# Graph layer on one core: one more column of edges off GpSimd's queue, four node chunks ahead of the edges, the last part pipelined by one

## The chip, the cores and the metric

The kernel runs on one core of a Trainium2 chip. The metric is the device time of one execution in microseconds, over every engine and every DMA. The engines are TensorE (PE; its weight loads are PEld), VectorE (DVE), ScalarE (ACT), GpSimd (POOL) and SyncE (SP); each works through its own instructions in order. A DMA that SyncE or ScalarE issues stands in that engine's queue (SPq, ACTq in the profile) among its other instructions.

## The reference

A layer of a graph network over N = 100,000 nodes of F = 32 values and E = 25,000 edges with H = 2 heads. The edges come sorted by their target node `dst`; `src` is random.

```python
h = jnp.maximum(_layernorm(x, axis=-1), 0.0)
...
en = (feat @ W2s + b2s).reshape(n, H, F)[src]
ev = (feat @ W2d + b2d).reshape(n, H, F)[dst]
e = leaky_relu(en + ev); e = sum(e * attn, axis=-1)
ee = exp(e - segment_max(e, dst)[dst])
alpha = ee / segment_sum(ee, dst)[dst]
msg = softmax(en * r_feat * alpha, axis=-1)
g_sum = sum(segment_sum(msg, dst, n), axis=1)
rst = (feat + g_sum) @ W1 + b1
return x + rst
```

Here `feat` is `h` and `r_feat` the edge attributes. (The lines are condensed from the reference.)

## The kernel before

**Nodes.** The 100,000 rows are worked in M = 13 chunks of up to 8,000 (125 partitions x 64 rows; the last chunk has 32). A chunk is loaded into one of three buffers `xm`, centred into `xcm` on VectorE (sum L1202, centring L1205), squared on ScalarE (L724), summed (L1208), its root taken on ScalarE (L729), inverted and scaled on VectorE (L1211, L1213). TensorE then turns it in units of four groups (L898), ScalarE takes the relu (L737), TensorE multiplies by W1 (L910, L911), and VectorE adds the result to x in place (L1221, `node_adds`), four units a chunk. `node_store` writes the chunk to the output, `node_load` fetches the next but two. MBEFORE = 3 chunks are done ahead of the edges, one after the other; each of the others goes with one edge group.

**Edges.** They lie on 128 partitions in C = 196 columns in two blocks (64 and 132 columns). For each column one row of x per partition has to be fetched for `src` and one for `dst`, into `ends`. Most of these are indirect DMAs on GpSimd (`gather`, L605), one per column and side, in column order. For the last SINGLE = 7 source columns and the short column 64, SyncE fetches instead, with one DMA per row, whose address it takes from a register (L559, L567); 32 registers are loaded at a time from the table `single_idx` (L554, L562). The table is made of `src_idx` on VectorE (`src_far`, L1129 to L1132), and ScalarE passes it through DRAM (L708 to L712). Edge work is done in NG = 13 groups of up to 16 columns: `edge_norm` on VectorE (L1248 to L1258) with a square (L837) and a root (L839) on ScalarE, transposes and products on TensorE, `edge_unit` and `edge_score` on VectorE. From group GA = 4 on, each group also carries one part of the last stage of the first block (`third(t)`), whose exponential is L789, whose flags are L783, and whose rows are added at L1438.

**Results.** The rows with the messages added are scattered over the output that the node stores have written. GpSimd does so by indirect DMA, one per column (`store_rows`, L664), after its last gather; SyncE stores STORED = 6 columns (L581) and the short column (L590) row by row, ScalarE ASTORED = 3 (L826). A row that goes nowhere is skipped. Before its stores SyncE waits for the table of row numbers `store_idx`, which ScalarE fetches after the relus of the last node chunk (L863), and for the landing of every node store:

```python
sp.wait_ge(s_row, 1)
sp.wait_ge(s_row_idx, 16)
for b in range(XB):
    sp.wait_ge(s_store[b], 32 * len(range(b, M, XB)))
```

After group 12 the eleven parts of the second block (12 columns each, `third(8)` to `third(18)`) follow one after the other, each in two units of 8 and 4 columns for TensorE, with ScalarE's row stores between its activations; then `fix(1)`. The order on every engine is the order of the loops written out for it.

## Time and profile before

| | |
|---|---|
| median of three runs | 726.92 us (726.88 to 728.28) |
| the profiled execution: its own time | 727.16 us |
| its span, first to last instruction | 725.5 us |
| granted TensorE clock over the span, mean | 0.695 |
| busy: POOL, DVE | 547.1 us (75%), 494.6 us (68%) |
| busy: PE, PEld, ACT | 306.9 us (42%), 248.8 us (34%), 182.8 us (25%) |
| DMA | 42.17 MB in 28,259 packets, mean 58 GB/s |

Busy time does not count the time in which an engine issues DMAs or loads registers, so a queue that does only this (SyncE's) has no row of its own in the table; its timeline has.

### The profile page before, as it was taken

Reading aid. Unit: us, or ns where it says so; the run is one execution under the profiler, and the core shown is the slowest. Engines: PE = TensorE matmul, PEld = TensorE weight load, DVE = VectorE, ACT = ScalarE, POOL = GpSimd, SP = SyncE. Lnnn points to the kernel's source line nnn. Section 1 sums busy time; section 2 is a strip of 40 time slices with the busy share of each in tenths; the row PEclk is TensorE's granted clock in tenths of the full one; section 3 lists DMA queues with packets and bytes.
Section 4 is the critical chain, followed back from the end, with each engine's and each line's share of the span. In section 5 each row is a group of like instructions: output and inputs, shape, how many; then the busy total and the mean of one; then the engine's idle time right before and its main releaser. Section 6 shows DMA issues by size and latency. Waiting matters only on the chain.

```text
span 725.5 us, 10314 instructions
## 1 busy us (share of the span) xinstructions
PE 306.9 (42%) x1873; PEld 248.8 (34%) x1873; DVE 494.6 (68%) x798; ACT 182.8 (25%) x278; POOL 547.1 (75%) x577
## 2 busy tenths in 40 slices
PE   0055258649543738383837271545112111113720
PEld 0055247448433636363626251433011111112610
DVE  6844588898968787878787574474875666766540
ACT  1212132232315242424242322132112121131110
POOL 6777777777777777777777777777777777777776
PEclk9986569789766978687969695767555555555555
DMA  5996552342314141414131211100000000000000
GB/s 81 280 185 106 129 131 67 76 126 45 97 14 126 16 126 15 127 15 126 16 98 15 70 18 38 15 13 8 9 9 10 14 14 12 13 13 13 14 13 11
DMA packets 28259, 42.17 MB, mean 58 GB/s; under 512 B 15419, under 2 KB 24686, under 8 KB 24938
## 3 DMA queue, kind: packets, MB, share of 16 engines
q10 hardware_dynamic: 5465, 22.80, 10.6%
q0 software_dynamic: 18272, 8.83, 8.6%
q1 hardware_dynamic: 4457, 9.88, 6.6%
q14 instruction: 50, 0.41, 0.2%
q8 instruction: 15, 0.25, 0.1%
HBM read 26.06 MB, written 16.04 MB: 58 GB/s over the span
## 4 chain that ended last, share of the span: by engine, by line
POOL 75%; issue 24%; DMA 0%; POOLq 0%
POOL ends L605 50%; POOL out_dram L664 25%; DMA src_idx<-in_src_dram 0%; POOLq L688 0%; POOLq L617 0%; POOLq L618 0%; POOLq L659 0%; POOLq L661 0%; POOLq L679 0%; POOLq L653 0%
## 5 line engine op out<-in xcount | busy, mean ns | idle before, releaser
L605 POOL DMA_INDIRECT ends<-in_x_dram,dst_idx x195 | 185.0, 949 | 59.4 <-issue 59.4
L664 POOL DMA_INDIRECT out_dram<-ends,scat_idx x186 | 181.4, 975 | 56.7 <-issue 56.7
L605 POOL DMA_INDIRECT ends<-in_x_dram,src_idx x188 | 178.0, 947 | 59.2 <-issue 57.0
L932 PE MATMUL ps_te<-ident,xce 128*128 128x128 f32 x98 | 27.5, 435 | 146.7 <-DVE xce L1258 131.2
L911 PE MATMUL ps_om<-w_blocks,htm 128*125 128x128 f32 x400 | 75.7, 316 | 0.0
L957 PE MATMUL ps_te<-ident,ends 128*128 128x128 f32 x49 | 15.7, 394 | 131.9 <-ACT ends L796 126.9
L1221 DVE TENSOR_TENSOR xm<-ps_om,xm 125x512 f32<-125x512 f32 x50 | 33.5, 687 | 54.6 <-PE ps_om L911 54.5
L932 PEld LDWEIGHTS ps_te<-ident,xce 128*128 128x128 f32 x98 | 17.5, 217 | 153.9 <-DVE xce L1258 133.6
L911 PEld LDWEIGHTS ps_om<-w_blocks,htm 128*125 128x125 f32 x400 | 64.6, 204 | 0.0
L898 PE MATMUL ps_tm<-ident,xcm 125*128 125x125 f32 x200 | 36.1, 310 | 60.2 <-DVE xcm L1213 49.2
L957 PEld LDWEIGHTS ps_te<-ident,ends 128*128 128x128 f32 x49 | 7.3, 189 | 136.0 <-ACT ends L796 129.4
L898 PEld LDWEIGHTS ps_tm<-ident,xcm 125*128 125x128 f32 x200 | 26.7, 162 | 64.7 <-DVE xcm L1213 26.5
L737 ACT ACTIVATE htm<-ps_tm 128x500 f32<-128x500 f32 x50 | 29.4, 588 | 76.9 <-PE ps_tm L898 76.9
L910 PE MATMUL ps_om<-bias_parts,ones 128*125 128x128 bf16 x200 | 46.0, 230 | 0.0
L999 PE MATMUL ps_s<-w2s_blocks,hte 128*128 128x256 f32 x98 | 39.6, 495 | 0.0
L1438 DVE TENSOR_TENSOR ends<-ps_b,ends 128x256 f32<-128x256 f32 (+1 forms) x30 | 11.2, 374 | 39.8 <-PE ps_b L964 39.8
L999 PE MATMUL ps_s<-w2d_blocks,hte 128*128 128x256 f32 x98 | 38.1, 479 | 0.0
L753 ACT ACTIVATE small_s<-ps_s 128x512 f32<-128x512 f32 (+1 forms) x25 | 14.7, 590 | 86.1 <-PE ps_s L999 86.1
L1208 DVE TENSOR_REDUCE varm<-sqm 125x64 f32<-125x2048 f32 (+1 forms) x13 | 28.6, 2203 | 10.4 <-ACT sqm L724 10.4
L724 ACT ACTIVATE sqm<-xcm 125x2048 f32<-125x2048 f32 (+1 forms) x13 | 24.0, 1845 | 44.2 <-DVE xcm L1205 44.2
L964 PE MATMUL ps_b<-w_blocks,ut 128*128 128x128 f32 x98 | 27.6, 415 | 13.4 <-ACT ut L802 13.4
L789 ACT ACTIVATE ends<-ends 128x768 f32<-128x768 f32 (+1 forms) x19 | 14.3, 753 | 70.8 <-DVE ends L1392 54.4
(215 smaller groups left out, 825.2 us busy)
## 6 DMA issues: line engine op xcount, KB each, us to landing
ends<-in_x_dram SPq DMA_DIRECT2D x976, 0.1 KB
out_dram<-ends SPq DMA_DIRECT2D x808, 0.1 KB
out_dram<-xm ACTq DMA_DIRECT2D x12, 896.0 KB
xm<-in_x_dram ACTq DMA_DIRECT2D x9, 896.0 KB
out_dram<-ends ACTq DMA_DIRECT2D x384, 0.1 KB
ends<-in_x_dram,dst_idx POOLq DMA_INDIRECT x195, 2.4
ends<-in_x_dram,src_idx POOLq DMA_INDIRECT x188, 2.4
out_dram<-ends,scat_idx POOLq DMA_INDIRECT x186, 2.1
```

What stands on the lines that cost most here:

```text
L605: nc.gpsimd.indirect_dma_start(ends[:, side, j, :], None, x, bass.IndirectOffsetOnAxis(ap=idx[:, j:j + 1], axis=0)).then_inc(done, 16)
L664: nc.gpsimd.indirect_dma_start(out, bass.IndirectOffsetOnAxis(ap=idx, axis=0), of, None, bounds_check=largest, oob_is_err=False).then_inc( ...
L724: nc.scalar.activation(sqm[:, 0:n, :], xcm[:, 0:n, :], ACT.Square).then_inc(s_msq, 1)
L737: nc.scalar.activation(htm[u % 2][:], ps_tm[:, 0:4 * PN], ACT.Relu).then_inc(s_htm, 1)
L898: t = nc.tensor.transpose(ps_tm[:, g * PN:(g + 1) * PN], flat(xcm[:, a:a + G, :]), ident[0:PN, 0:PN])
L910: nc.tensor.matmul(o, ones[:, 0:PN], biased("b1"), start=True, stop=False)
L911: mm = nc.tensor.matmul(o, htm[u % 2][:, g * PN:(g + 1) * PN], w1_blocks[:], start=False, stop=True)
L932: t = nc.tensor.transpose(ps_te[:, o * EP:(o + 1) * EP], flat(xce[:, side, c + a * G:c + (a + 1) * G, :]), ident[0:EP, 0:EP])
L964: mm = nc.tensor.matmul(ps_b[0:EP, a * G * F:(a + 1) * G * F], ut[:, a * EP:(a + 1) * EP], w1_blocks[:], start=True, stop=True)
L999: mm = nc.tensor.matmul(o, rows_t[a], w[:], start=False, stop=f == len(factors) - 1)
L1208: V.reduce_sum(varm[:, 0:n], sq, AX.X).then_inc(s_mvar, 1)
L1221: V.tensor_tensor(o, ps_om[u % 2][0:PN, :], o, ALU.add).then_inc(s_done, 1)
```

## The change

- Columns. SyncE fetches SINGLE = 6 source columns in place of 7, ScalarE the FETCHED = 3 before them, row by row as SyncE does (`rows_fetched`), so GpSimd gathers two source columns fewer. SyncE stores 7 columns in place of 6, ScalarE 3 as before, GpSimd one fewer.
- ScalarE issues its 384 fetches in the edge groups: 14 behind each group's square, 6 behind each relu of a node unit, what is left in group 10.
- The table for the fetches is loaded straight from the inputs by six DMAs on ScalarE's queue (`load_single`), ahead of the weights, and scaled in one instruction on VectorE.
- MBEFORE is 4, and these four chunks overlap: chunk m + 1 is summed and centred, into a second buffer in the room of later columns of `ends`, while chunk m is still in its units. GpSimd therefore waits, ahead of its first gather of the second block, until the transposes of the fourth chunk are done.
- In the edge groups ScalarE does a part's flags and exponential (`third_flags`, `third_exp`) ahead of the edges' root.
- The parts of the second block are pipelined by one: part t + 1 begins on VectorE before part t ends, and TensorE, ScalarE and VectorE take the 12 columns as one unit. ScalarE stores 32 rows beside each part.

Cut to its core:

```diff
-    SINGLE = 7
+    SINGLE = 6
     SINGLE0 = C - SINGLE
+
+    FETCHED = 3
+    FETCHED0 = SINGLE0 - FETCHED
     AT_ONCE = 32
-
-    STORED = 6
+    AT_FETCHED = 2 * SHORT + EP * SINGLE
+
+    STORED = 7
...
-    MBEFORE = 3
+    MBEFORE = 4
...
+        def centred(m):
+            return xcm_other if m < MBEFORE and m % 2 else xcm
...
+        def load_single(engine, src_of, dst_of, done):
+            def part(at, of, p0, p1, n, e, step):
+                engine.dma_start(single_idx[0:1, at:at + (p1 - p0) * n].rearrange("a (p c) -> a p c", c=n),
+                                 bass.AP(tensor=of.tensor, offset=of.offset + e, ap=[[0, 1], [step, p1 - p0], [1, n]]),
+                                 allow_slow_non_contiguous=True).then_inc(done, 16)
+
+            part(0, src_of, 0, SHORT, 1, EDGE0[1], CB)
...
-            sp.wait_ge(s_single_idx, 48)
+            sp.wait_ge(s_far, 2)
...
-                    if j == SHORT_COL or side == 0 and j >= SINGLE0:
+                    if j == SHORT_COL or side == 0 and j >= FETCHED0:
...
             for g, (c0, n) in enumerate(GROUPS):
                 if g == GA:
+
+                    pool.wait_ge(s_tm, sum(CHUNKS[(MBEFORE - 2) // 2 * 2 + 1]))
                     pool.wait_ge(s_src[1], 16 * IDX_DMAS[1])
...
-                    pool.wait_ge(s_row, FIRST3[t] + i + 1)
-                    for j in range(max(c0 + c, POOL0), c0 + c + m):
-                        if j == SHORT_COL:
-                            continue
-                        store_rows(scat_idx[:, j:j + 1], base[:, j, :], s_scat[t])
-                        scattered[t] += 1
+                pool.wait_ge(s_row, t + 1)
+                for j in range(max(c0, POOL0), c0 + n):
+                    if j == SHORT_COL:
+                        continue
+                    store_rows(scat_idx[:, j:j + 1], base[:, j, :], s_scat[t])
+                    scattered[t] += 1
...
             load_indices(act, 0, src_idx, src, s_src[0])
             load_indices(act, 1, src_idx, src, s_src[1])
+            load_single(act, src, dst, s_single_idx)
...
+            node_square(0)
             for m in range(MBEFORE):
-                node_square(m)
+                if m:
+                    first = CHUNKS[m - 1][0]
+                    node_relu(m - 1, units=(first + 1, first + 2))
                 node_sqrt(m)
                 if m:
+                    node_relu(m - 1, units=(first + 2, first + MU))
+                    if m - 2 + XB < M and m > 1:
+                        node_load(m - 2 + XB)
                     node_store(m - 1)
-                node_relu(m)
-                if m:
-                    node_load(m - 1 + XB)
+                if m + 1 < MBEFORE:
+                    node_square(m + 1)
+                    node_relu(m, units=(CHUNKS[m][0], CHUNKS[m][0] + 1))
+            node_relu(MBEFORE - 1)
+            node_load(MBEFORE - 2 + XB)
...
+            def rows_fetched():
+                act.wait_ge(s_far, 2)
+                for e0 in range(0, EP * FETCHED, AT_ONCE):
+                    e1 = min(e0 + AT_ONCE, EP * FETCHED)
+                    _, nodes = nc.values_load_multi_w_load_instructions(
+                        single_idx[0:1, AT_FETCHED + e0:AT_FETCHED + e1], engines=[mybir.EngineType.Activation],
+                        min_val=0, max_val=(N - 1) * ROW_BYTES, skip_runtime_bounds_check_because="src has nodes of x")
+                    for e, v in enumerate(nodes, e0):
+                        p, j = e // FETCHED, FETCHED0 + e % FETCHED
+                        act.dma_start(ends[p:p + 1, 0, j, :].bitcast(u8), x_bytes[ds(v, ROW_BYTES)]).then_inc(s_fetched, 16)
+                        yield
+
+            fetched = rows_fetched()
+
+            def fetch_some(n):
+                for _ in range(n):
+                    next(fetched, None)
...
+                fetch_some(14 if g < NG - 3 else EP * FETCHED)
+                if t is not None:
+                    third_flags(t)
+                    third_exp(t)
...
-                if t is not None:
-                    third_exp(t)
...
+                    third_turn(t)
                     third_rows(t)
...
-                    node_relu(m)
+                    node_relu(m, 6)
...
-            stored = rows_stored()
-            next(stored)
-            next(stored)
+            store_some(32)
...
+            third_flags(T0[1])
+            third_exp(T0[1])
             for t in range(T0[1], NG3):
-                if t == BORDER[1]:
+                if t == BORDER[0]:
                     act.wait_ge(s_bz, 1)
                     nc.scalar.activation(border_er, border_er, ACT.Exp).then_inc(s_bexp, 1)
-                third_exp(t, stored)
-                next(stored, None)
+                else:
+                    store_some(24)
+                third_turn(t)
+                store_some(2)
                 third_rows(t)
+                if t + 1 < NG3:
+                    third_flags(t + 1)
+                    store_some(6)
+                    third_exp(t + 1)
...
                 pe.wait_ge(s_runt, t + 1)
-                for i, (c, n) in enumerate(UNITS3[t]):
-                    q = FIRST3[t] + i
-                    if q:
-                        pe.wait_ge(s_ut, q)
-                    for a in range(n // G):
-                        mm = nc.tensor.transpose(ps_te[:, a * EP:(a + 1) * EP],
-                                                 flat(run_t[k][u % 2][:, c + a * G:c + (a + 1) * G, :]), ident[0:EP, 0:EP])
-                    mm.then_inc(s_tu, 1)
-                    pe.wait_ge(s_ut, q + 1)
-                    if q:
-                        pe.wait_ge(s_row, q)
-                    for a in range(n // G):
-                        mm = nc.tensor.matmul(ps_b[0:EP, a * G * F:(a + 1) * G * F], ut[:, a * EP:(a + 1) * EP],
-                                              w1_blocks[:], start=True, stop=True)
-                    mm.then_inc(s_ou, 1)
+                n = GROUPS3[t][1]
+                if t:
+                    pe.wait_ge(s_ut, t)
+                for a in range(n // G):
+                    mm = nc.tensor.transpose(ps_te[:, a * EP:(a + 1) * EP],
+                                             flat(run_t[k][u % 2][:, a * G:(a + 1) * G, :]), ident[0:EP, 0:EP])
+                mm.then_inc(s_tu, 1)
+                pe.wait_ge(s_ut, t + 1)
+                if t:
+                    pe.wait_ge(s_row, t)
+                for a in range(n // G):
+                    mm = nc.tensor.matmul(ps_b[0:EP, a * G * F:(a + 1) * G * F], ut[:, a * EP:(a + 1) * EP],
+                                          w1_blocks[:], start=True, stop=True)
+                mm.then_inc(s_ou, 1)
 
             def fix(k):
...
+
+            norm = node_norm(0)
+            next(norm)
+            next(norm)
             for m in range(MBEFORE):
-                for _ in node_norm(m):
+                adds = node_adds(m - 1) if m else iter(())
+                following = node_norm(m + 1) if m + 1 < MBEFORE else iter(range(2))
+                early = m + 1 < XB
+                if early:
+                    next(following)
+                next(adds, None)
+                next(adds, None)
+                next(norm)
+                next(norm)
+                for _ in adds:
                     pass
-                if m + 1 < MBEFORE:
-                    for _ in node_adds(m):
-                        pass
+                if not early:
+                    next(following)
+                next(following)
+                norm = following
...
+                if c0 + n > FETCHED0:
+                    dve.wait_ge(s_fetched, 16 * EP * FETCHED)
...
-                for i, (c, m) in enumerate(UNITS3[t]):
-                    dve.wait_ge(s_ou, FIRST3[t] + i + 1)
-                    o = flat(base[:, c0 + c:c0 + c + m, :])
-                    V.tensor_tensor(o, ps_b[0:EP, 0:m * F], o, ALU.add).then_inc(s_row, 1)
+                dve.wait_ge(s_ou, t + 1)
+                o = flat(base[:, cols, :])
+                V.tensor_tensor(o, ps_b[0:EP, 0:n * F], o, ALU.add).then_inc(s_row, 1)
...
+
+            group = third(T0[1])
+            next(group)
             for t in range(T0[1], NG3):
                 if t == BORDER[0]:
                     border_products()
                 if t == BORDER[1]:
                     border_weights()
-                for _ in third(t):
-                    pass
+                next(group)
+                following = third(t + 1) if t + 1 < NG3 else iter(range(4))
+                next(following)
+                next(group)
+                next(group)
+                group = following
```

How the order moves on VectorE ahead of the edges, from the second node chunk to the first edge sum (`xm` is the node buffer and takes the adds, `xcm` the centred rows, `varm` the sums of squares, `ps_few<-xm` the chunk's sum, `stdm` the root). Before:

```order
L1202 TENSOR_REDUCE ps_few<-xm 125x64 [waits s_load1]
L1205 SCALAR_TENSOR_TENSOR xcm<-ps_few,xm 125x2048 [waits s_msum]
L1208 TENSOR_REDUCE varm<-sqm 125x64 [waits s_msq]
L1211 RECIPROCAL ps_few<-stdm 125x64 [waits s_mstd]
L1213 TENSOR_TENSOR xcm<-xcm,ps_few 125x2048 [waits s_mrstd]
L1221 TENSOR_TENSOR xm<-ps_om,xm 125x512 [waits s_om] x4
L1202 TENSOR_REDUCE ps_few<-xm 125x64 [waits s_load2]
L1205 SCALAR_TENSOR_TENSOR xcm<-ps_few,xm 125x2048 [waits s_msum]
L1208 TENSOR_REDUCE varm<-sqm 125x64 [waits s_msq]
L1211 RECIPROCAL ps_few<-stdm 125x64 [waits s_mstd]
L1213 TENSOR_TENSOR xcm<-xcm,ps_few 125x2048 [waits s_mrstd]
L1221 TENSOR_TENSOR xm<-ps_om,xm 125x512 [waits s_om] x2
```

And now, from the first two adds of the second chunk to the last adds ahead of the edges:

```order
L1296 TENSOR_TENSOR xm<-ps_om,xm 125x512 [waits s_om] x2
L1281 TENSOR_REDUCE varm<-sqm 125x64 [waits s_msq]
L1286 RECIPROCAL ps_few<-stdm 125x64 [waits s_mnorm,s_mstd]
L1288 TENSOR_TENSOR xcm<-xcm,ps_few 125x2048 [waits s_mrstd]
L1296 TENSOR_TENSOR xm<-ps_om,xm 125x512 [waits s_om] x2
L1275 TENSOR_REDUCE ps_few<-xm 125x64 [waits s_mcent,s_load0]
L1278 SCALAR_TENSOR_TENSOR ends<-ps_few,xm 125x2048 [waits s_msum]
L1296 TENSOR_TENSOR xm<-ps_om,xm 125x512 [waits s_om] x2
L1281 TENSOR_REDUCE varm<-sqm 125x64 [waits s_msq]
L1286 RECIPROCAL ps_few<-stdm 125x64 [waits s_mnorm,s_mstd]
L1288 TENSOR_TENSOR ends<-ends,ps_few 125x2048 [waits s_mrstd]
L1296 TENSOR_TENSOR xm<-ps_om,xm 125x512 [waits s_om] x4
```

The adds of a chunk now stand on both sides of the next chunk's scaling; chunks alternate between `xcm` and `ends`; the last row holds two adds of the third chunk and two of the fourth.

ScalarE in edge group 5 (`sqe` the squares, `stde` the root, `cont_f` the flags, `ends<-ends` the exponential, `hte` the relu of the turned edge rows). Before, from its square on:

```order
L837 ACTIVATE sqe<-xce 128x1024 [waits s_ecent]
L839 ACTIVATE stde<-vare,eps 128x32 [waits s_evar]
L528 DMA out_dram<-xm 112x2048 [waits s_done]
L528 DMA out_dram<-xm 13x2048
L724 ACTIVATE sqm<-xcm 125x2048 [waits s_mcent]
L783 ACTIVATE cont_f<-cont_in 128x256
L789 ACT_TABLE_LOAD
L789 ACTIVATE ends<-ends 128x512 [waits s_z]
L745 ACTIVATE hte<-ps_te 128x512 [waits s_b,s_te]
L729 ACT_TABLE_LOAD
L729 ACTIVATE stdm<-varm,eps 125x64 [waits s_mvar]
L745 ACTIVATE hte<-ps_te 128x512 [waits s_b,s_te]
```

And now, behind the square and the first two of its fetches:

```order
L879 TENSOR_LOAD single_idx
L884 DMA ends<-in_x_dram 1x128 x12
L821 ACTIVATE cont_f<-cont_in 128x256
L829 ACT_TABLE_LOAD
L829 ACTIVATE ends<-ends 128x512 [waits s_z]
L906 ACT_TABLE_LOAD
L906 ACTIVATE stde<-vare,eps 128x32 [waits s_evar]
L559 DMA out_dram<-xm 112x2048 [waits s_done]
L559 DMA out_dram<-xm 13x2048
L752 ACTIVATE sqm<-xcm 125x2048 [waits s_mcent]
L775 ACTIVATE hte<-ps_te 128x512 [waits s_b,s_te]
L757 ACTIVATE stdm<-varm,eps 125x64 [waits s_mvar]
```

Fourteen fetches and one register load have come between the square and the root, and the flags and the exponential with its table load have moved ahead of the root; the nodes' root (`stdm`) has no table load any more.

## Rows read from the trace of the kernel before

**Rows 1.** The page: the span, and the chain that ended last, by engine and by line

```profile
span 725.5 us, 10314 instructions
...
POOL 75%; issue 24%; DMA 0%; POOLq 0%
...
POOL ends L605 50%; POOL out_dram L664 25%; DMA src_idx<-in_src_dram 0%; POOLq L688 0%; POOLq L617 0%; POOLq L618 0%; POOLq L659 0%; POOLq L661 0%; POOLq L679 0%; POOLq L653 0%
```

**Rows 2.** The page's groups: POOL's two gathers and its row stores; busy us, mean ns, idle

```profile
L605 POOL DMA_INDIRECT ends<-in_x_dram,dst_idx x195 | 185.0, 949 | 59.4 <-issue 59.4
...
L664 POOL DMA_INDIRECT out_dram<-ends,scat_idx x186 | 181.4, 975 | 56.7 <-issue 56.7
...
L605 POOL DMA_INDIRECT ends<-in_x_dram,src_idx x188 | 178.0, 947 | 59.2 <-issue 57.0
```

**Rows 3.** Timeline of POOL, first gather and last store: start us, us, what [idle before]

```profile
3.77 1.12 POOL L605 DMA_INDIRECT ends<-in_x_dram,src_idx  x1 [2.17 <-DMA src_idx<-in_src_dram]
...
722.96 0.97 POOL L664 DMA_INDIRECT out_dram<-fix_rows,fix_idx  x1 [0.30 <-issue]
```

**Rows 4.** Timeline of SyncE's DMA queue, its row fetches and row stores

```profile
75.94 379.55 SPq L567 DMA_DIRECT2D ends<-in_x_dram  x896
457.82 241.86 SPq L581 DMA_DIRECT2D out_dram<-ends  x768
701.86 12.01 SPq L590 DMA_DIRECT2D out_dram<-ends  x40
```

**Rows 5.** Timeline of VectorE, its last instruction

```profile
704.47 0.19 DVE L1451 TENSOR_TENSOR fix_rows<-ps_tm,fix_base 128x32 f32<-128x32 f32 x1 [0.72 <-PE ps_tm L976]
```

**Rows 6.** SyncE's queue: one batch in its timeline; lines 567 and 562, ns min/median/max

```profile
379.96 2.16 SPq L567 DMA_DIRECT2D ends<-in_x_dram  x7
...
L567 SPq DMA_DIRECT2D ends<-in_x_dram x896: 227/228/1433, 75.9 to 455.3; - x180
...
L562 SPq TENSOR_LOAD <-single_idx x28: 2117/2126/4196, 73.7 to 442.6; - x28
```

**Rows 7.** Timeline of ScalarE's DMA queue: table of rows, last node store

```profile
430.67 0.23 ACTq L863 DMA_DIRECT2D sqm<-scat_rows  x1
434.01 0.78 ACTq L528 DMA_DIRECT2D out_dram<-xm  x2
```

**Rows 8.** Timeline of VectorE ahead of the edges: two node chunks, first edge sum

```profile
28.23 2.29 DVE L1205 SCALAR_TENSOR_TENSOR xcm<-ps_few,xm 125x2048 f32<-125x2048 f32 x1
...
55.78 2.29 DVE L1208 TENSOR_REDUCE varm<-sqm 125x64 f32<-125x2048 f32 x1 [1.97 <-ACT sqm L724]
59.08 2.29 DVE L1213 TENSOR_TENSOR xcm<-xcm,ps_few 125x2048 f32<-125x2048 f32 x1
...
69.08 0.69 DVE L1221 TENSOR_TENSOR xm<-ps_om,xm 125x512 f32<-125x512 f32 x1 [1.53 <-PE ps_om L911]
...
93.59 1.22 DVE L1248 TENSOR_REDUCE ps_few<-ends 128x32 f32<-128x1024 f32 x1
```

**Rows 9.** Timeline of ScalarE: first two relus of the second node chunk

```profile
62.55 0.59 ACT L737 ACTIVATE htm<-ps_tm 128x500 f32<-128x500 f32 x1 [4.10 <-PE ps_tm L898]
64.33 0.59 ACT L737 ACTIVATE htm<-ps_tm 128x500 f32<-128x500 f32 x1 [1.19 <-PE ps_tm L898]
```

**Rows 10.** Timeline of VectorE: the edge sums of groups 8 and 9

```profile
362.92 1.23 DVE L1248 TENSOR_REDUCE ps_few<-ends 128x32 f32<-128x1024 f32 x1
...
403.28 1.23 DVE L1248 TENSOR_REDUCE ps_few<-ends 128x32 f32<-128x1024 f32 x1 [4.83 <-DMA ends<-in_x_dram,dst_idx]
```

**Rows 11.** Group 5: ScalarE's square and root, VectorE's reciprocal of that root

```profile
257.65 1.06 ACT L837 ACTIVATE sqe<-xce 128x1024 f32<-128x1024 f32 x1 [2.10 <-DVE xce L1250]
...
263.49 0.32 ACT L839 ACTIVATE stde<-vare,eps 128x32 f32<-128x32 f32 x1 [4.77 <-DVE vare L1253]
...
265.56 0.35 DVE L1256 RECIPROCAL ps_few<-stde 128x32 f32<-128x32 f32 x1
```

**Rows 12.** Timeline of SyncE's queue while ScalarE also stores rows

```profile
559.86 39.27 SPq L581 DMA_DIRECT2D out_dram<-ends  x121
```

126 lines of the change are left out of this document (69 added, 57 removed).

## The prediction

> **What bounds the kernel now.** I read the page's chain first: 75% of the span is POOL's indirect DMAs and 24% is the 0.30 us of issue ahead of each, with nothing else in it [rows 1]. The groups by line say what these are: 383 gathers at about 948 ns and 186 stores at 975 ns, so 1.25 and 1.275 us apiece with their issue [rows 2]. POOL's timeline runs from 3.77 us to 723.93 us without a gap longer than that issue, and the span ends 1.6 us later [rows 3]. So POOL is the bound, and whoever would shorten the kernel must take DMAs from it. The next question is who is second. The timeline of SyncE's queue shows it: row by row it fetches until 455.5, stores from 457.82, and its last DMA ends at 713.87 [rows 4]; VectorE ends at 704.66 [rows 5]. SyncE therefore has only 10 us to spare, and it is a serial queue: a fetch takes 228 ns, and seven stand in 2.16 us, so (2.16 - 0.23)/6 = 0.32 us from one start to the next; 32 of them need a register load of 2.13 us first [rows 6]. Over the whole stretch that is 379.55/896 = 0.424 us a fetch and 241.86/768 = 0.315 us a store (stores to nowhere are skipped and shorter) [rows 4, 6].
>
> **POOL.** One more source column leaves POOL for SyncE and ScalarE together (6 + 3 fetched for 7), in fact two (columns from C-9 on instead of C-7), and one stored column (7 + 3 for 6 + 3). That is 2 x 1.25 + 1 x 1.275 = 3.8 us less, and POOL would end the span at 721.7. Its new wait ahead of the second block, for the transposes of the fourth node chunk, costs nothing: POOL gets there after 128 gathers, at 3.77 + 128 x 1.25 = 164, and those transposes are issued near 105 (below). If this cover were gone, every microsecond of it would be a microsecond of the kernel.
>
> **SyncE, its length.** One fetched column fewer: 128 x 0.424 = 54 us. It also starts its fetches some 3 us sooner, as the numbers no longer pass through DRAM, so it is through near 398. One stored column more: 128 x 0.315 = 40.3 us, so the 896 stores take 282.2 us where 768 took 241.86.
>
> **SyncE, its start.** The sum of 54 and 40 looks like a gain. But the stores do not follow the fetches at once; they wait for the table of rows (issued by ScalarE behind the last node chunk) and for the landing of the last node store, because both write the output. Before, these were issued at 430.67 and 434.01, well ahead of the 455.5 at which SyncE was through: hidden [rows 7]. Now SyncE is through at 398 and this becomes the wait that ends last. So when does the last node chunk leave? It is one edge group earlier (group 8 in place of 9), and the group starts later. Step by step:
>
> (a) Ahead of the edges. Before, three chunks at (93.59 - 28.23)/3 = 21.8 us each bring the first edge sum to 93.59 [rows 8]. Now there are four, overlapped. The first chunk is centred at 28.23 + 2.29 = 30.5; I add 1.5 us for six index loads ahead of the weights on ScalarE's queue and a longer conversion on VectorE (an estimate from half a microsecond for each DMA issue). Then, in the order that now stands: sum 2.3, squares' sum 2.3, root and reciprocal 1.0, scaling 2.3 and centring 2.3 bring the second chunk's centring to 42.2. From one centring to the next it is: square 2.0, first relu to the end of the second add 7.2 (62.55 to 69.77), squares' sum to scaling 5.6 (55.78 to 61.37), two adds 2.3, centring 2.3, in all 19.4 [rows 8, 9]. That gives 61.6 for the third; the fourth needs its sum behind the adds (2.3) and a load that is issued late (3, an estimate): 86.3. From there 2.0 + 7.2 + 5.6 to its scaling and 8.4 (61.37 to 69.77) to its second add: the first edge sum at 109.5, 16 us later than before. Bounds: 103, if VectorE's work hides more of PE's, and 115.4, which is 93.59 + 21.8 with no overlap at all.
>
> (b) Eight edge groups. From group 0 to group 8 it took 362.92 - 93.59 = 269.3 us, and only at group 9 did VectorE wait for a gather, so this is the compute's own pace [rows 8, 10]. Into each of these groups ScalarE now puts 14 fetches behind the square and 24 behind the relus, by SyncE's price 38 x 0.32 = 12.2 us and 1.2 register loads of 2.1 [rows 6]. How much of these 14.7 us is on the path? Not the 14 by themselves: from the square (257.65) to the root (263.49) the engine waited 4.77 us for VectorE, about what 14 fetches take (4.5) [rows 11]; the exponential moved ahead of the root adds 2.3, but VectorE reads the root only at 265.56, 1.8 later. Nor the 6 behind each relu: relus came 1.78 us apart (62.55, 64.33), six fetches take 1.92 [rows 9]. What is left is 0.2 a relu, 0.8 behind the last, and the register load, which has no cover where it falls and about half where it falls into the square's gap. I take 2 us a group, 16 in all; ends: -1 (the later root is made up, since the root of the nodes no longer needs a table load of 1.28) and 14.7 (all on the path). The value is near the lower end because the rows show ScalarE waiting where the fetches are put. Group 8 starts at 109.5 + 269.3 + 16 = 395.
>
> (c) From the start of the last chunk's group to its store it took 434.01 - 403.28 = 30.7 [rows 7, 10]; with this group's own share and one register load 35. Store issued at 430, landed 432, register load 2.1: SyncE's first row store at 434, where it was 457.82.
>
> **The sum.** 434 + 282.2 = 716.3; 2.2 for the load ahead of the last 40 rows and 12.0 for them [rows 4]: 730.5; 1.6 to land: 732.1. POOL is done at 721.7, so SyncE sets the end. Profiled span to run is 727.16 - 725.5 = 1.66, and the profiled run is 0.24 above the median of 726.92. 732.1 + 1.66 - 0.24 = 733.5, written as **733 us**, 0.8% slower.
>
> The rest costs nothing while SyncE or POOL is last. The second block's parts, pipelined by one, and the single add for 12 columns save VectorE time in a stretch where it ended 19 us ahead of POOL [rows 5]; if they did not, it could be late by 19 before anyone saw it. The last 40 fetches of ScalarE in group 10 take 17 us and may hold the groups 10 to 12 back by 10, which is covered by the same 19. ScalarE's 384 stores stay as many.
>
> **Rule and row.** In a stretch where ScalarE stores beside it, SyncE issued 121 stores in 39.27 us, 0.325 us each against 0.315 over all its 768, so little or nothing is lost by two queues at work [rows 4, 12]; the sum goes by 0.315. The Trainium skill, DMA: Bandwidth & Descriptors, section Issuing engines are not separate DMA queues, says that DMAs begun by different engines run on the same 16 and interleave, and that starting them from several engines saves only the issuing time, which it calls usually small beside the DMA itself. By that rule in its strict form ScalarE's fetches would be paid for by SyncE's (rival 3), and the run would take far more than 733; by the row it is the issuing time that fills SyncE's queue here, and 733 stands.
>
> **Rivals.**
> 1. POOL stays last (not slower). If SyncE's first row store comes by 423.7, that is 10 us before my 434, its end falls behind POOL's 721.7 and the run takes 723.4. For it: both the 16 of (a) and the 16 of (b) are sums of waits that I overlaid, and each could be 8 too high. Against: nothing in the rows makes either zero. The point at which it decides is the start of edge group 8 at 385. Chance 0.27; between 423.7 and 428.5 the result is no change within 0.2%, which is what a measurement of this kernel can tell.
> 2. The fetches lie on the edge groups' path. ScalarE's queue is in order; if 5 us of each group's 14.7 are on the path, group 8 starts 24 later, the stores with it, and the run takes 757; with 3.5 it is 745. For it: the register loads, and SyncE's fetches took 0.424 us on average where the bare ones take 0.32 and the loads 0.07, so something else holds them at times [rows 4, 6]. Against: the 4.77 us of wait that they fill [rows 11]. Chance 0.18.
> 3. The queues hinder each other: if SyncE and ScalarE share one pace of fetches, SyncE's 768 fetches then take 379.55/896 x 1152 = 488 us instead of 325, it is through at 560 and the run ends near 860; half of that effect is still near 780. Against: SyncE's pace beside ScalarE's stores [rows 12]. Chance 0.03.
> 4. The change does not do what it says: the wait on the fourth chunk stops POOL. It would need the transposes after 164, 55 us late. Chance 0.01.
> The forecast itself, SyncE last between 726 and 742: 0.51.
>
> **Numbers.** Faster by over 0.2% (below 725.5): 0.26, nearly all of rival 1. Within 0.2% (725.5 to 728.4): 0.13, from the overlap of rival 1 and the forecast. Slower: 0.61. Range 722 to 748: it takes in POOL's floor of 723.4 and (b) up to 4 us a group; beyond lie most of rival 2's upper part and rival 3, under 0.1.
>
> **What the new profile would show.** Chain of waits: SyncE's queue (or no POOL) at the end, its first row store near 434 and waiting for a node store, not for its fetches, which end near 398. Edge sum of group 0 at 109, of group 8 at 395, 35 to 39 us apart in between. POOL ends near 722 without a gap. The forecast is wrong if SyncE's row stores begin before 424, or if POOL shows a wait of its own.

## The result and the profile after

The changed kernel takes 756.6 us (median of 4 runs, 755.09 to 757.05) where the kernel before took 727.06 on the same chip: ratio 1.0395, 95% interval 1.0383 to 1.0408. It is 4% slower. The forecast was 733 with a range of 722 to 748. The side is right, the size is not, and the range does not hold the time.

The profiled run took 757.05 us, its span 755.4. The timeline and the waits of SyncE's queue in the kernel after, beside [rows 4]:

```profile
76.94 324.10 SPq L598 DMA_DIRECT2D ends<-in_x_dram  x768
456.22 283.80 SPq L612 DMA_DIRECT2D out_dram<-ends  x896
742.27 12.01 SPq L621 DMA_DIRECT2D out_dram<-ends  x40
...
SPq L604 <- DMA out_dram<-xm: 52.9, 1, 52.9
```

SyncE sets the end: 742.27 + 12.01 = 754.28, and the span ends 1.1 later. It was through with its fetches at 401.0, then stood 52.9 us for the landing of a node store, and stored its first row at 456.22. The last store of nodes behind which it waits, and what ScalarE did ahead of it (timeline of ScalarE; ACTq is its DMA queue):

```profile
441.63 0.59 ACT L765 ACTIVATE htm<-ps_tm 128x500 f32<-128x500 f32 x1 [1.23 <-PE ps_tm L971]
441.70 4.40 ACTq L884 DMA_DIRECT2D ends<-in_x_dram  x6
446.20 0.59 ACT L765 ACTIVATE htm<-ps_tm 128x500 f32<-128x500 f32 x1 [3.98 <-issue]
446.28 1.86 ACTq L884 DMA_DIRECT2D ends<-in_x_dram  x6
448.18 0.26 ACTq L929 DMA_DIRECT2D sqm<-scat_rows  x1
450.46 0.79 ACTq L559 DMA_DIRECT2D out_dram<-xm  x2
```

The relu at 446.20 waited 3.98 us for nothing but its own queue: six fetches with a register load among them took 4.40 us.

POOL, beside [rows 3]. Its waits, and its timeline at the end of the first block's stores and at its last:

```profile
POOL out_dram L699 <- DVE ends L1528: 33.5, 1, 33.5
...
549.50 0.97 POOL L699 DMA_INDIRECT out_dram<-fix_rows,fix_idx  x1 [0.31 <-issue]
583.97 0.97 POOL L699 DMA_INDIRECT out_dram<-ends,scat_idx  x1 [33.50 <-DVE ends L1528]
...
751.20 0.97 POOL L699 DMA_INDIRECT out_dram<-fix_rows,fix_idx  x1 [0.30 <-issue]
```

So POOL has a gap of its own: 33.5 us for the second block's first rows, whose write VectorE began at 583.13. Without it POOL would be done at 718.7; with it, 752.2, only 2.1 us ahead of SyncE. **Two queues are late, by two different waits, and end within 2.1 us of each other.** Whoever mends one sees only the other.

The edge sums in VectorE's timeline show the lateness grow, beside [rows 8] (group 0 at 93.59) and [rows 10] (groups 8 and 9 at 362.92 and 403.28); here groups 0, 8, 9, 10, 11 and 12, and the row that POOL waited for:

```profile
120.86 1.22 DVE L1339 TENSOR_REDUCE ps_few<-ends 128x32 f32<-128x1024 f32 x1
...
411.28 1.22 DVE L1339 TENSOR_REDUCE ps_few<-ends 128x32 f32<-128x1024 f32 x1
...
450.35 1.22 DVE L1339 TENSOR_REDUCE ps_few<-ends 128x32 f32<-128x1024 f32 x1
...
478.99 1.22 DVE L1339 TENSOR_REDUCE ps_few<-ends 128x32 f32<-128x1024 f32 x1
...
517.69 0.95 DVE L1339 TENSOR_REDUCE ps_few<-ends 128x24 f32<-128x768 f32 x1
...
541.28 0.69 DVE L1339 TENSOR_REDUCE ps_few<-ends 128x16 f32<-128x512 f32 x1
...
583.13 0.56 DVE L1528 TENSOR_TENSOR ends<-ps_b,ends 128x384 f32<-128x384 f32 x1 [2.21 <-PE ps_b L1036]
```

Groups 0 to 8 now take 290.4 us instead of 269.3, and group 10, where ScalarE issues its last 40 fetches, 38.7 us. There the timeline of ScalarE, and the waits of VectorE from 395 to 585, say why:

```profile
481.57 15.71 ACTq L884 DMA_DIRECT2D ends<-in_x_dram  x40
497.33 0.42 ACT L821 ACTIVATE cont_f<-cont_in 128x256 f32<-128x256 f32 x1 [14.77 <-issue]
...
DVE ps_few L1347 <- ACT stde L906: 28.1, 5, 17.4
```

The root of group 10 stands behind the fetches in ScalarE's queue, and VectorE waited 17.4 us for it.

The same wait stands in the groups before. The reciprocals of groups 4 to 6, the first groups that carry a part, in VectorE's timeline:

```profile
272.16 0.36 DVE L1347 RECIPROCAL ps_few<-stde 128x32 f32<-128x32 f32 x1 [2.08 <-ACT stde L906]
310.56 0.36 DVE L1347 RECIPROCAL ps_few<-stde 128x32 f32<-128x32 f32 x1 [4.63 <-ACT stde L906]
348.97 0.36 DVE L1347 RECIPROCAL ps_few<-stde 128x32 f32<-128x32 f32 x1 [4.11 <-ACT stde L906]
```

In group 7 it is 4.41, and over groups 0 to 7 VectorE waited 17.7 us for that root; the kernel before lists no wait for it in these groups.

### The profile page after: what moved, and what is told of

Same layout as the page of the kernel before. It is cut to its first block, busy times and chain, and to the rows that moved or that the text cites. A ratio compares the mean times of both kernels' runs of the same rounds, so it can differ in the third digit from the quotient of the medians.

```text
span 755.4 us, 11074 instructions
## 1 busy us (share of the span) xinstructions
PE 325.9 (43%) x1873; PEld 267.2 (35%) x1873; DVE 493.2 (65%) x785; ACT 179.0 (24%) x265; POOL 543.1 (72%) x574
## 4 chain that ended last, share of the span: by engine, by line
ACTq 21%; PE 19%; POOL 17%; DVE 17%; issue 12%; ACT 8%; DMA 6%; SPq 0%; POOLq 0%; DVEq 0%
POOL out_dram L699 17%; ACTq L884 13%; PE ps_s L1071 6%; PE ps_om L984 3%; ACTq L879 3%; DMA xm<-in_x_dram 3%; PE ps_te L1005 2%; DMA out_dram<-xm 2%; DVE varm L1281 2%; PE ps_tm L971 2%; DVE xcm L1288 2%; DVE leak L1357 1%; ACT sqm L752 1%; DVE xce L1349 1%; ACTq L864 1%
## 5 line engine op out<-in xcount | busy, mean ns | idle before, releaser
L984 PE MATMUL ps_om<-w_blocks,htm 128*125 128x128 f32 x400 | 90.8, 356 | 0.0
L984 PEld LDWEIGHTS ps_om<-w_blocks,htm 128*125 128x125 f32 x400 | 76.3, 238 | 0.0
L1005 PEld LDWEIGHTS ps_te<-ident,xce 128*128 128x128 f32 x98 | 17.4, 216 | 159.0 <-DVE xce L1349 145.5
L971 PE MATMUL ps_tm<-ident,xcm 125*128 125x125 f32 x168 | 32.1, 323 | 64.3 <-ACT htm L765 36.7
L983 PE MATMUL ps_om<-bias_parts,ones 128*125 128x128 bf16 x200 | 50.5, 253 | 8.9 <-ACT htm L765 8.9
L971 PEld LDWEIGHTS ps_tm<-ident,xcm 125*128 125x128 f32 x168 | 22.1, 165 | 71.0 <-ACT htm L765 44.0
L1071 PE MATMUL ps_s<-w2d_blocks,hte 128*128 128x256 f32 x98 | 38.7, 485 | 0.0
L983 PEld LDWEIGHTS ps_om<-bias_parts,ones 128*125 128x125 bf16 x200 | 33.8, 169 | 9.8 <-issue 9.8
L1347 DVE RECIPROCAL ps_few<-stde 128x32 f32<-128x32 f32 (+2 forms) x13 | 4.5, 349 | 45.8 <-ACT stde L906 45.8
L1357 DVE TENSOR_TENSOR leak<-ps_s,small_s 128x512 f32<-128x512 f32 (+1 forms) x25 | 16.9, 675 | 26.1 <-ACT small_s L783 26.1
L836 ACT ACTIVATE ends<-ends 128x384 f32<-128x384 f32 (+1 forms) x19 | 14.9, 784 | 79.8 <-issue 69.2
L1275 DVE TENSOR_REDUCE ps_few<-xm 125x64 f32<-125x2048 f32 (+1 forms) x13 | 28.7, 2205 | 6.6 <-DMA xm<-in_x_dram 6.5
```

The costliest lines, as they stand in the source:

```text
L971: t = nc.tensor.transpose(ps_tm[:, g * PN:(g + 1) * PN], flat(rows[:, a:a + G, :]), ident[0:PN, 0:PN])
L983: nc.tensor.matmul(o, ones[:, 0:PN], biased("b1"), start=True, stop=False)
L984: mm = nc.tensor.matmul(o, htm[u % 2][:, g * PN:(g + 1) * PN], w1_blocks[:], start=False, stop=True)
L1005: t = nc.tensor.transpose(ps_te[:, o * EP:(o + 1) * EP], flat(xce[:, side, c + a * G:c + (a + 1) * G, :]), ident[0:EP, 0:EP])
L1071: mm = nc.tensor.matmul(o, rows_t[a], w[:], start=False, stop=f == len(factors) - 1)
L1275: V.reduce_sum(summ[:, 0:n], a, AX.X).then_inc(s_msum, 1)
```

## The experiments

Theory, formed on these rows: the time is lost in two places, (1) ScalarE's 384 fetches stand on the path of the edge groups and so delay both the last node store (SyncE's start) and the second block's first rows (POOL's wait); (2) the lead-in with four chunks is longer than forecast. Rivals: the pipelined parts themselves are late; the split of SyncE's columns alone costs the time; four chunks ahead is the loss, and three would mend it. Most experiments are single runs. The runs of the changed kernel lie up to 2 us apart (755.09 to 757.05) and two runs of one edit about 1 us (725.89 and 726.88), so smaller differences are read as none. In all experiments that start from the changed kernel, "first row store" is SyncE's and "the wait" is POOL's for the second block's first rows. Times of "before" beside them are of the same chip.

**1. No fetches by ScalarE.** POOL gathers the three columns again.

```diff
-    FETCHED = 3
+    FETCHED = 0
```

(The two DMAs that load their part of `single_idx` and VectorE's wait for the fetched rows go too.)

> The changed kernel, but ScalarE fetches nothing; GpSimd gathers those three source columns. Theory (ScalarE's fetches lengthen every edge group, and the late edge groups set both SyncE's start and the first row of the second block): from edge sum of group 0 to that of group 8 it takes 269 to 274 us instead of 290, SyncE's first row store comes near 427 instead of 456, GpSimd's 33 us wait is gone, and with 569 indirect DMAs GpSimd is last again: span 725 to 728, run 727 to 730. Rival (the late start comes from the lead-in of four chunks alone, 120.9 instead of 93.6): the pace of the groups stays at 36 us, SyncE's first row store stays past 445 and the run past 745.

725.89 us, before 727.88. Group 0 to group 8 took 262.5 us (117.14 to 379.64), no wait of POOL, first row store at 414.17. All 30 us come back at once, and SyncE's first row store comes 13 us sooner than expected (the run 1 us under its range). So ScalarE's fetches cost 290.4 - 262.5 = 27.9 us over eight groups, 3.5 us a group, and without them the rest of the change is not slower than the kernel before. VectorE's waits in these groups say where they lie: 17.7 us for the edges' root (none without fetches), and 31.6 us for the products ahead of the adds where it is 26.2 without. A slower TensorE can be only a small part of it: its granted clock over these groups was 0.76 with the fetches and 0.78 without, and its busy time 164.5 and 160.1 us. Timed again, the kernel without fetches takes 726.88 against 727.48, ratio 0.999 (0.998 to 0.9999), hardly to be told from no change.

> The kernel without ScalarE's fetches once more, timed: 725.5 to 726.3 against 726.9 to 727.9 of the kernel before, ratio 0.997 to 0.999. Both issue the same 571 indirect DMAs, so GpSimd's bound is the same but for the mean length of one.

**2. Three chunks ahead, as before.**

```diff
-    MBEFORE = 4
+    MBEFORE = 3
```

> The changed kernel with three overlapped chunks ahead of the edges instead of four. Theory (SyncE waits for the landing of the last node store, wherever that lies): edge sum of group 0 near 92 instead of 121, but the last chunk moves back to group 9, so SyncE's first row store comes near 456 to 462, and the run stays within 5 us of 757, SyncE being last; GpSimd's wait for the first row of the second block shrinks from 33 to some 15 us. Rival (the fourth chunk ahead of the edges is the loss): the run falls by the 29 us that the lead-in is shorter, to about 728.

766.48 us, before 727.88, 9.9 above the change. The first edge sum comes 30 us sooner (90.64), but one more group has to carry a node chunk, its store leaves later, and the first row store comes at 465.64, 4 us behind the range expected; the run was to stay within 5 us of 757 and did not. SyncE sets the end, and POOL's wait is 4.5 us where some 15 were expected. The rival falls: given the fetches, the fourth chunk ahead is a gain.

**3. SyncE's columns as before.**

```diff
-    SINGLE = 6
+    SINGLE = 7
-    STORED = 7
+    STORED = 6
```

> The changed kernel, but SyncE fetches seven columns and stores six, as before the change (GpSimd one gather fewer, one store more). Theory (two queues end together, SyncE's at 755.4 and GpSimd's near 754 because of its 33 us wait): SyncE ends near 715 to 720, GpSimd still waits 33 us and ends the span at 753 to 756, so 40 us off SyncE's queue buy less than 3 us. Rival (SyncE's queue alone sets the end): the run falls to about 725 to 730.

754.10 us, before 727.88. SyncE's last row store now ends at 714.5, 40 us sooner, and the time does not move by more than 2.5: POOL's wait is 29.7 us and its last store starts at 749.84. This shows that POOL's gap alone was enough for the loss.

**4. Only SyncE's columns, on the kernel before.**

```diff
-    SINGLE = 7
+    SINGLE = 6
-    STORED = 6
+    STORED = 7
```

> The kernel before with only SyncE's columns changed: six fetched, seven stored; GpSimd's indirect DMAs stay 569 in number. Theory (the 54 us of fetches are off the path, the 40 us of stores are on it): SyncE is through with fetching near 401, waits for the last node store, starts its row stores near 438 and ends near 735: run 736 to 740, the lone price of this part 10 us. Rival (the stores follow the fetches): SyncE starts 54 us earlier, ends near 700, and the run stays at 727.

743.45 us, before 727.88. The timeline of SyncE's queue in this run:

```profile
74.16 327.76 SPq L567 DMA_DIRECT2D ends<-in_x_dram  x768
442.46 283.96 SPq L581 DMA_DIRECT2D out_dram<-ends  x896
728.68 12.01 SPq L590 DMA_DIRECT2D out_dram<-ends  x40
```

It was through with its fetches at 401.9 and waited 38.3 us for the node store that before was hidden [rows 7]. Of the 54 us saved in the fetches only 15.4 reach the first row store (442.46 for 457.82), and 42 us more of stores come behind it, so SyncE ends 26.8 us later than before; 10 of these were its slack, and the run is 15.6 us longer. The direction is as expected, the size is not: 736 to 740 was expected, and the first row store came 4.5 us later than the 438 of the expectation.

**5. and 6. One fetched column, in one place only.** First 14 behind each group's square (the diff), then 4 behind each relu.

```diff
-    FETCHED = 3
+    FETCHED = 1
-                    node_relu(m, 6)
+                    node_relu(m)
```

> The changed kernel with one column fetched by ScalarE in place of three (GpSimd gathers the other two), 14 fetches behind the square of each edge group and none behind the relus. From group 0 to group 8 the changed kernel took 290.4 us and the one without fetches 262.5, so 38 fetches and 1.2 register loads cost 3.5 us a group. Theory A (in proportion to the queue's time, wherever they stand): 14 of 38 cost 1.3 us a group, 273 us over the eight. Theory B (the 14 hide in the wait for the sum of squares, the relus' do not): under 0.5 us a group, 262 to 266. In both SyncE's first row store comes by 427, GpSimd with 567 DMAs ends near 721.7 and the run takes 723 to 725.

> As the run before, but the one column is fetched in fours behind the 34 relus of the edge groups (16 a group) and none behind the squares. Theory A: 16 of 38, 1.5 us a group, 274 us from group 0 to group 8. Theory B (relus 1.75 us apart leave room for 5.4 fetches, so four are hidden but for those behind the last relu of a group, which hold up the next square): 1.3 us plus half a register load, 2.3 us a group, 280 us. SyncE ends 4 to 10 us below GpSimd's end, run 723 to 726.

In the second the relus carry 4 each (`node_relu(m, 4)`) and the square none. Measured 727.93 and 729.88 us, before 727.0. Groups 0 to 8 took 269.8 and 275.0 us where no fetches gave 262.5: 0.9 us a group for 14 behind the square, 1.6 us for 16 behind the relus. By count the change's load of 14 and 24 is then 0.9 + 24/16 x 1.6 = 3.3 us a group, near the 3.5 of experiment 1. In these two single runs a fetch is dearer behind a relu, 0.10 us, than behind the square, 0.065; but the square is no free place, as VectorE waited 8.0 us for the edges' root in its eight groups. Both runs missed the 723 to 726 expected: SyncE ends last in both, at 725.2 and 727.1, since its first row stores come at 426.61 and 428.87.

**7. A fourth column stored by ScalarE, without fetches.**

```diff
-    ASTORED = 3
+    ASTORED = 4
...
-                    store_some(24)
+                    store_some(32)
...
-                    store_some(6)
+                    store_some(8)
```

> The kernel without ScalarE's fetches, but ScalarE stores four columns beside the last part in place of three (42 rows a part), GpSimd one fewer: 568 DMAs. Theory (GpSimd is last and ScalarE's queue has room in the last part): the run falls by one store of 1.27 us, to 724.6. Rival (ten more stores a part lengthen the parts, and GpSimd waits for rows again or ScalarE ends last): 728 or more.

726.03 us, before 727.0, where 724.6 was expected: no gain over no_fetch; ScalarE's last stores end at 721.55 and POOL's last one starts at 721.80.

**8. The kernel before with four chunks ahead.** Its chunks don't overlap.

```diff
-    MBEFORE = 3
+    MBEFORE = 4
```

> The kernel before with four chunks ahead of the edges, one after the other as its three were, and nothing else. Theory: edge sum of group 0 near 117 (93.6 + 24), that is no later than the 117 to 121 of the overlapped lead-in of the changed kernel, whose overlap would then have brought nothing; the groups catch up with the gathers by group 10 or so, and the run stays at 727. Rival (the overlap works): group 0 is 8 us or more later than in the changed kernel.

728.13 us, before 727.0. The first edge sum came at 119.23 us, where the change with its overlapped chunks has 120.86 and the change without fetches 117.14. In the thirteen profiles here that have the same overlapped lead-in it ends between 116.4 and 121.3, so 119.23 lies among them: **the overlap of the node chunks gives next to nothing.** In the kernel before the fourth chunk added 119.23 - 93.59 = 25.6 us.

**9. The fetches in the lead-in.** One column fetched, 114 of its 128 rows among the node chunks ahead of the edges and the last 14 behind the square of group 0.

```diff
-    FETCHED = 3
+    FETCHED = 1
...
+            fetch_some(30)
             node_square(0)
             for m in range(MBEFORE):
                 if m:
...
                     node_relu(m - 1, units=(first + 1, first + 2))
+                    fetch_some(16)
                 node_sqrt(m)
                 if m:
                     node_relu(m - 1, units=(first + 2, first + MU))
+                    fetch_some(12)
...
-                    node_relu(m, 6)
+                    node_relu(m)
```

> The changed kernel with one column fetched by ScalarE in place of three, and 114 of the 128 fetches placed ahead of the edges, where ScalarE's queue waits 5 to 15 us between its activations (30 behind the weights, then 16 and 12 beside each chunk), 14 behind the square of group 0. Theory (a fetch costs what it delays, not its time in the queue): edge sum of group 0 at 117 to 121 and of group 8 at 380 to 384 as without fetches, SyncE's row stores from 416, GpSimd with 567 DMAs ends at 721.8 and the run takes 724.5 to 725: 1.2 us below the kernel without fetches and faster than the kernel before. Theory A (price in proportion to the queue's time): the lead-in grows by up to 45 us. If SyncE ends last the span is SyncE's first row store + 299.

732.07 us against 727.48, ratio 1.0051 (1.0035 to 1.0068): the expectation failed. The groups are as fast as without fetches (262.4), but group 0 starts at 134.25, so SyncE stores its first row at 431.12 instead of 414.17 and ends last, at 729.5. ScalarE and VectorE in their timelines of this run:

```profile
84.51 0.83 ACTq L557 DMA_DIRECT2D xm<-in_x_dram  x2
85.38 0.83 ACTq L559 DMA_DIRECT2D out_dram<-xm  x2
...
103.33 2.29 DVE L1278 TENSOR_REDUCE ps_few<-xm 125x64 f32<-125x2048 f32 x1 [18.33 <-DMA xm<-in_x_dram]
```

The fourth chunk's load stands behind the fetches in ScalarE's queue and leaves at 84.51 instead of 79.23, and with it 0.9 us behind leaves a node store of the same size. VectorE's sum came 18.8 us after the load's issue where the change has 9.55 (88.78 - 79.23).

**10. SyncE as before, the fetches spread.** As 3, with 7 behind each relu to make the burst of group 10 smaller.

```diff
-                    node_relu(m, 6)
+                    node_relu(m, 7)
```

> As the run with SyncE's columns as before, but seven fetches behind each relu, so that 6 instead of 40 are left for the square of group 10. Theory (that burst of 15.7 us makes group 10 9 us longer and GpSimd's wait for the first row of the second block with it): groups 10 to 11 30 us apart instead of 38.7, groups 0 to 8 up to 4 us longer, GpSimd's wait 23 to 26 us instead of 30, run 746 to 750. Rival (GpSimd's wait comes from the late groups alone): the run stays at 754 or rises.

751.15 us, before 727.48. Group 10 shrinks from 38.7 to 24.6 us, but groups 0 to 8 take 303 instead of 290.4, and POOL's wait stays at 27.9. The run was expected at 746 to 750, with up to 4 us more in the groups and a wait of 23 to 26: what the burst gives back, the relus take.

**11. The first relu ahead of the next square, no fetches.**

```diff
                         node_load(m - 2 + XB)
+                    if m == MBEFORE - 1:
+                        node_relu(m, units=(CHUNKS[m][0], CHUNKS[m][0] + 1))
                     node_store(m - 1)
                 if m + 1 < MBEFORE:
-                    node_square(m + 1)
                     node_relu(m, units=(CHUNKS[m][0], CHUNKS[m][0] + 1))
+                    node_square(m + 1)
```

> The kernel without ScalarE's fetches, with ScalarE's order ahead of the edges changed: the first relu of a chunk ahead of the next chunk's square, and ahead of the node store behind the third chunk. Theory (the overlap brought nothing because ScalarE's queue holds the first relu back: 2 us in each of three chunks behind the next square, 5 us in the last behind the node store): edge sum of group 0 at 105 to 110 instead of 117.1, group 8 at 368 to 373, SyncE's row stores from 405 to 407 (its fetches end at 402.8), the run unchanged at 725.9 since GpSimd is last. Rival (TensorE and the load of the fourth chunk set the pace): 115 or more.

726.59 us, before 727.48. The first edge sum comes at 112.23, 4.9 us sooner than in experiment 1, a little less than expected. In the change that relu waited 6.09 us because the store of the chunk before stood ahead of it in ScalarE's queue. The time stays that of POOL.

**12. and 13. Two fetched columns instead of three,** first with the change's split of SyncE, then with that of before.

```diff
-    FETCHED = 3
+    FETCHED = 2
```

> The change with ScalarE fetching two columns (256 rows) in place of three; the third goes back to POOL. By the theory (3.5 us for each group of 38 fetches, and the burst of group 10 on the path of that group), the fetches are all issued in group 6, group 8 starts some 5 us earlier (406), the last node store 3.5 us further forward since its own group has none: SyncE's first row store near 447.5, its end near 733.6 + 12.0, the run near 748. POOL's wait for the first row of the second block falls from 33.5 to about 15 (8.7 for the start of group 10, 9 for the burst). Rival, that POOL's wait belongs to the pipelined parts and not to ScalarE's fetches: it stays near 25 to 30 whatever the fetches.

> The same with SyncE's seven fetched and six stored columns of the kernel before. Here POOL's wait and not SyncE's queue is the end, so the run should fall with it: from 754.1 to near 738. Rival (the wait belongs to the parts): within 5 us of 754.

742.17 and 725.0 us, before 728.23. The direction was as expected and the size was missed: 748 and 738 were expected, and POOL's wait does not fall to 15 us but to 0.3. The fetches are all out in group 6, and the groups behind it need 33.6, 29.8, 24.0, 23.9 and 23.6 us where the change needs 39.0, 39.1, 28.6, 38.7 and 23.6. Group 12 starts at 506.96, 34.3 us sooner; 14.8 of these lie in group 10, whose burst of 40 was thought to cost 9. POOL's waits and the rows it needs, in the first of the two:

```profile
POOL out_dram L699 <- DVE ends L1528: 0.3, 1, 0.3
...
506.96 0.69 DVE L1339 TENSOR_REDUCE ps_few<-ends 128x16 f32<-128x512 f32 x1
...
548.84 0.56 DVE L1528 TENSOR_TENSOR ends<-ps_b,ends 128x384 f32<-128x384 f32 x1 [2.20 <-PE ps_b L1036]
```

From the last edge sum to that row it is 41.9 us here as in the change (541.28 to 583.13), so the parts are not what is late, and that rival falls. What stays of the first kernel's loss is SyncE's split (13.9 us over before, near the 15.6 of experiment 4), and it goes when the split does.

**14. The burst behind the rows.** As 3, with the 40 fetches of group 10 behind its part's turn and rows.

```diff
-                fetch_some(14 if g < NG - 3 else EP * FETCHED)
+                if g <= NG - 3:
+                    fetch_some(14)
...
                     third_turn(t)
                     third_rows(t)
+                if g == NG - 3:
+                    fetch_some(EP * FETCHED)
```

> Three columns fetched, SyncE as before (seven and six), but ScalarE's last 40 fetches stand in group 10 behind the turn and the rows of its part, not behind its square. If the burst's place is what POOL waits for, 9 us of the 10 that group 10 lost come back and the run is near 745. If the burst holds back group 11 just as well (its square is due 4 us behind the rows), the wait stays within 4 us of 30 and the run within 4 of 754.1; that is the likelier of the two, since 15.7 us of issue have 4 us of idle time there.

749.96 us, before 728.23; POOL's wait is 26.6. This is near the likelier case of the expectation (within 4 us of 754.1): the edge sum of group 11 now waits 7.8 us for the fetched rows to land, and groups 10 and 11 start 38.1 us apart, hardly less than 38.7.

**15. and 16. The two columns timed, and a fourth stored column on top.**

> Two columns fetched by ScalarE, SyncE with seven fetched and six stored, in five rounds against the kernel before. POOL has 2 gathers fewer (186 for 188 of the source) and no wait above 2.5 us, so its last DMA starts some 2.2 us sooner: ratio near 0.997, 725 us. If that is chance, the ratio is 1.000.

> The same, and ScalarE stores a fourth column of rows for POOL. POOL has one or two DMAs fewer (1.28 us each); ScalarE's last row store, issued until 694 here, comes some 30 us later, about where POOL ends. If it stays below 720 the run takes 723.7; if ScalarE's queue or the rows' turn are late, 725 to 727.

The second has the edit of experiment 7 on top of the first, which is that of 12 and of 3.

Two columns fetched, with SyncE's seven and six: 725.29 against 727.68 us, ratio 0.9967 (0.9955 to 0.998). **This version is faster than the change, and than the kernel before by 0.3%**, a small gain whose interval does not reach 1. Its page and POOL's timeline show POOL as the bound again:

```profile
POOL 75%; issue 24%; DMA 0%; POOLq 0%
...
721.02 0.99 POOL L699 DMA_INDIRECT out_dram<-fix_rows,fix_idx  x1 [0.30 <-issue]
```

POOL's last store starts 1.94 us sooner than before [rows 3], which is the gain. The fourth stored column turned it into a loss: 733.0 us, ratio 1.0065 (1.0049 to 1.0082), where 723.7 or at worst 727 was expected. There POOL waits seven times, 11.6 us in all, for the rows of parts, and ScalarE's row stores end at 730.5. Its trace has the parts' turn on ScalarE (L836) held up for 93.2 us in all by what stands ahead in its own queue, 62.0 us with three columns; so the longer stores are the likely cause, but no run tried it.

## Why the prediction was wrong

**What held.** POOL is second and not last; SyncE's own lengths were right (fetches through at 401.0 for 398, 896 stores in 283.80 for 282.2, the last 40 in 12.01 for 12.0), and its start is set by the landing of the last node store, as the prediction said. (The fetches did not begin 3 us sooner, though, but 1 us later, at 76.94 for 75.94.) SyncE's fetches took 324.10/768 = 0.422 us each with ScalarE fetching 384 rows beside it, where they took 0.424 alone [rows 4]: rival 3 falls. The Trainium skill, DMA: Bandwidth & Descriptors, section Issuing engines are not separate DMA queues, holds that starting DMAs from several engines saves the issuing time only, and calls it usually small beside the DMA. That it is saved agrees with the unchanged pace; here it is not small, as 768 fetches fill 324.10 us of SyncE's queue.

**The sum.** It erred by 22.2 us in the first row store (456.22 for 434), by 1.6 in the stores, and the rest cancels. The 22.2 are 11.4 in (a), 5.1 in (b) and 5.9 in (c), less 0.2 of rounding. By its own steps:

(a) The first edge sum at 109.5; measured 120.86, so 11.4 too early. The prediction counts from the end of one centring to the end of the next. VectorE's timeline of the change has the third centring, and the fourth chunk's sum and centring:

```profile
62.02 2.28 DVE L1278 SCALAR_TENSOR_TENSOR xcm<-ps_few,xm 125x2048 f32<-125x2048 f32 x1
...
88.78 2.29 DVE L1275 TENSOR_REDUCE ps_few<-xm 125x64 f32<-125x2048 f32 x1 [5.75 <-DMA xm<-in_x_dram]
91.11 2.29 DVE L1278 SCALAR_TENSOR_TENSOR ends<-ps_few,xm 125x2048 f32<-125x2048 f32 x1
```

Up to the second chunk the working was right (42.27 for 42.2). The third centring ends at 64.30 for 61.6, mostly because the two adds behind the scaling, put at 2.3 us, took 4.4: they still waited for their products. The fourth ends at 93.40 for 86.3: the adds again (4.0), and a load for which VectorE waited 5.75 us where 3 were allowed. From there to the edges it took 27.5 us for 23.2, nearly all of it in the last part, where the adds of two chunks took 12.1 us for 8.4. The "no overlap" bound of 115.4 was no bound either. It used the mean of three chunks, whose last is cheaper: without overlap the fourth cost 25.6, not 21.8 (experiment 8).

(b) 16 us of fetches in eight groups. Measured, the fetches cost 27.9 (experiment 1), and the rest of the change gains 6.8 in these groups (262.5 for 269.3), which was put at nearly nothing: VectorE waits 3.3 us for the nodes' root, whose table load is gone, where it waited 10.1. The price was not 2 us a group but 3.5. **The step that failed** is the cover, in both places. Behind the square, 4.5 us of fetches and 2.3 of exponential were set against the 4.77 of ScalarE's wait and 1.8 until VectorE reads the root, "Not the 14 by themselves". Left out was the edges' root's own table load of 1.28, which the new order puts ahead of it; and with a register load the fourteen fetches take 7.0 us (262.44 to 269.51) and not 4.5. VectorE waited 17.7 us for that root, and 8.0 even with these fetches alone (experiment 5). Behind the relus, 0.2 a relu, 0.8 behind the last and a register load without cover were counted. These terms, with 1.2 loads of 2.1 taken as covered by half only in the square's share, come to some 3.5 us a group (0.6 + 0.8 + 2.1), and 2 was taken, by reason of the same wait of ScalarE. That 3.5 is also the measured price is chance: most of the measured wait is at the root, where these terms have little. The timeline of ScalarE in the change shows what happens:

```profile
145.54 1.90 ACTq L884 DMA_DIRECT2D ends<-in_x_dram  x6
147.54 0.59 ACT L765 ACTIVATE htm<-ps_tm 128x500 f32<-128x500 f32 x1 [1.48 <-PE ps_tm L971]
147.61 1.86 ACTq L884 DMA_DIRECT2D ends<-in_x_dram  x6
149.58 0.59 ACT L765 ACTIVATE htm<-ps_tm 128x500 f32<-128x500 f32 x1 [1.45 <-PE ps_tm L971]
...
334.78 4.70 ACTq L884 DMA_DIRECT2D ends<-in_x_dram  x6
339.52 0.78 ACTq L557 DMA_DIRECT2D xm<-in_x_dram  x2
340.35 1.06 ACT L900 ACTIVATE sqe<-xce 128x1024 f32<-128x1024 f32 x1 [5.05 <-issue]
```

Relus are 2.05 us apart instead of 1.78, which is small; but where a register load falls among them the six fetches last 4.4 to 4.7 us with a relu or a square behind them. The fetches behind the last relu also hold back the next square, and with it that group's root.

(c) From group 8's sum to the first row store 39; measured 44.9. The node store left 39.2 us after the sum for 35. Without fetches in that group it left 29.1 us after it, and with two columns, whose fetches are over by then, 30.0: so the 26 fetches of this group cost 9 to 10 us where 4.3 were taken. From the store's issue to SyncE's first store it was 5.76 us for 4.1.

**The missed wait.** The prediction said that VectorE "could be late by 19 before anyone saw it", and set the delay of the burst alone, 10 us, against that. Three things are wrong here. The 19 us are those at the end; what counts is POOL's arrival at the second block's rows. Here the kernel before has, in the timelines of VectorE (edge sums of groups 10, 11 and 12, first rows of the second block) and of POOL (first store of the second block):

```profile
443.30 1.23 DVE L1248 TENSOR_REDUCE ps_few<-ends 128x32 f32<-128x1024 f32 x1 [9.32 <-DMA ends<-in_x_dram,dst_idx]
...
473.25 0.96 DVE L1248 TENSOR_REDUCE ps_few<-ends 128x24 f32<-128x768 f32 x1 [7.60 <-DMA ends<-in_x_dram,dst_idx]
...
493.69 0.68 DVE L1248 TENSOR_REDUCE ps_few<-ends 128x16 f32<-128x512 f32 x1
...
532.61 0.42 DVE L1438 TENSOR_TENSOR ends<-ps_b,ends 128x256 f32<-128x256 f32 x1 [1.98 <-PE ps_b L964]
...
555.72 0.97 POOL L664 DMA_INDIRECT out_dram<-ends,scat_idx  x1 [0.31 <-issue]
```

POOL arrived 22.7 us after its first rows (533.0). In the change the last edge sum is 47.6 us later (541.28 for 493.69), the rows come 3.0 later behind it (41.9 for 38.9), and POOL is there 5.0 sooner (550.8): 47.6 + 3.0 + 5.0 - 22.7 = 32.9, and its timeline has 33.5. Second, the lateness of group 8, 32 us in the prediction's own terms and 48.4 measured, was not carried on to this place. Third, neither was what can be made up on the way. In the kernel before, VectorE waited 21.7 us for gathers at groups 9 to 11 [rows 10, and the rows above], and the last node chunk now stands one group earlier. With two columns fetched, group 8 starts 42.6 us late (405.55) and group 12 only 13.3, since groups 8 to 12 take 101.4 us and not 130.8. In the change they take 130.0: the fetches in groups 8 to 10 eat all that could have been made up, 28.6 us. So what was missed is the price of these last fetches, 28.6 us for some 16 (4.3 in group 8, 2 in group 9, 10 for the burst), and with it the wait of POOL. Whether 32 us at group 8 alone would have made POOL wait, no run shows.

**The rivals.** Rival 2 (the fetches on the path) is the one that came, with a chance of 0.18, and its mechanism is the right one. Its figure of 757 is for 5 us a group and is near the time by luck: it was 3.5 us a group, for which it gave 745, and the lead-in and step (c) bring the rest. Rival 1 rested on (a) and (b) being too high; both were too low. The effect on POOL would have come even had SyncE been fast (experiment 3).

What stays open: of the 11.4 us that (a) missed, the order of experiment 11 accounts for 4.9; how the rest divides between the late load and the mixed queues was not tried. With two columns the time from group 6 to group 12 is 34.0 us shorter than with three (173.4 for 207.4), where the theory had foreseen some 18 (8.7 for the start of group 10, 9 for the burst). By the starts above 5.4 us of it lie in group 7, 9.2 in group 8, 4.7 in group 9 and 14.8 in group 10, each of which has fetches in the one kernel and none in the other; what each fetch costs there was not tried alone.

## What to carry to other kernels

Keep one account of lateness: each engine's slack at each meeting point is spent once, and a delay found early in the sum has to be carried to every later consumer, less what is made up on the way, and not only to the one that sets the end. Here the account at POOL's second block was never made. Work put "into the gaps" of an engine in order must be priced by its longest piece (a register load of 2.1 us and six DMAs, 4.4 to 4.7 us; with fourteen, 7.0 us) against the shortest gap, and with everything else that the change moves into the same gap, not by its mean against the mean. With SyncE's split as before, two columns were free and the third cost 29 us (725.0 and 754.10): such a load is best tried one step at a time, and the step before the cliff was the faster kernel.

## What the hardware showed that was not expected

A load and a store of a node chunk (125 x 2048 x 4 bytes = 1.02 MB each), issued 0.9 us apart, brought the load's data 18.8 us after its issue; with 3.8 us between them (79.23 and 83.07) it was 9.55. Whether nearness alone does this was not tried. A 128-byte fetch on ScalarE's queue costs 0.32 us of issue (14 in 4.47 us); 40 in a row with a register load among them take 15.71, 0.39 each.
